# Embedding lookups of two table pairs fetched row by row from SyncE's queue instead of by GpSimd's gathers

### What does this kernel compute?

```python
for W, b in bot:
    x = relu(x @ W.T + b)                                   # 13 -> 512 -> 256 -> 64
E = vmap(lambda tab, ix: tab[ix].sum(axis=1))(emb_tables, sparse_idx)
Tcat = concatenate([x[:, None, :], E], axis=1)              # 27 vectors of 64
Z = einsum('bim,bjm->bij', Tcat, Tcat)
h = concatenate([x, Z[:, li, lj]], axis=1)                  # 64 + 351
for i, (W, b) in enumerate(top):
    h = h @ W.T + b                                         # 415 -> 512 -> 256 -> 1
    h = sigmoid(h) if last else relu(h)
```

### What was edited?

Two of the 163 pairs, pair 4 of groups 9 and 14, are no longer gathered by GpSimd. Their row numbers (2 x 1024 integers, laid out on the host) are loaded into SBUF behind the first span's loads; SyncE reads 32 of them at a time into registers and issues one transfer of 256 bytes for each row, into two buffers of their own. VectorE waits for eight semaphores, one for each table and lookup, before it adds such a pair up. GpSimd's ring counts only its own 161 pairs, and the estimate by which the sums are placed in VectorE's order counts only pairs that GpSimd has done. The loads of table halves for the spans after the first move from SyncE to ScalarE, which issues them at the first unit after the half that frees the buffer.

```diff
+ROWS_BY_SP = ((9, 4), (14, 4))
+ROW_SLOTS = 2
+ROWS_AT_ONCE = 32
...
+    by_sp = {fetches.index(f): e for e, f in enumerate(ROWS_BY_SP)}
+    by_pool = [n for n in range(len(fetches)) if n not in by_sp]
+    pool_before = [sum(1 for n in by_pool if n < m) for m in range(len(fetches) + 1)]
+    lanes_at_once = lanes // ROWS_AT_ONCE
+    rows_per_pair = 2 * lookups * lanes
...
+    def landed_by(us):
+        gathered_pairs = (us - US_HEAD - US_MARGIN) / US_PAIR
+        return max(n for n in range(len(fetches) + 1) if pool_before[n] <= max(0, gathered_pairs))
...
+        row_list = corner[112:113, 0:len(ROWS_BY_SP) * rows_per_pair].bitcast(I32)
...
-            def load_half(k):
-                s, u = uses[k // 2]
-                sp.wait_ge(multiplied, half_end[k - 2])
-                sp.dma_start(table[:, k % 2, :, :].rearrange("p c d -> p (c d)"), split_rows[2 * u + k % 2]
-                             ).then_inc(table_in[k % 2], 16)
+            def fetch_rows(begin, end):
+                for n in range(begin, end):
+                    e, n = divmod(n, rows_per_pair // ROWS_AT_ONCE)
+                    j, a = divmod(n, lanes_at_once)
+                    g, k = ROWS_BY_SP[e]
+                    t, lookup = 2 * k + j // lookups, j % lookups
+                    first = a * ROWS_AT_ONCE
+                    if e >= ROW_SLOTS and n == 0:
+                        sp.wait_ge(summed, fetches.index(ROWS_BY_SP[e - ROW_SLOTS]) + 1)
+                    _, rows = nc.values_load_multi_w_load_instructions(
+                        row_list[:, e * rows_per_pair + n * ROWS_AT_ONCE:e * rows_per_pair + (n + 1) * ROWS_AT_ONCE],
+                        engines=[mybir.EngineType.SP], min_val=0, max_val=rows_per_table - 1,
+                        skip_runtime_bounds_check_because="a lookup is a row of its table, as for the reference")
+                    for lane, row in enumerate(rows):
+                        sp.dma_start(rows_in_place[first + lane:first + lane + 1, e % ROW_SLOTS, j // lookups, lookup, :],
+                                     emb[t, bass.ds(row, 1), :]).then_inc(row_landed[e % ROW_SLOTS][j], 16)
...
-            for n in range(2):
-                sp.wait_ge(split_out[n], 16 * MOST_KEPT)
-            for k in range(first_halves, 2 * len(uses)):
-                load_half(k)
+            sp.dma_start(row_list[:, 0:len(ROWS_BY_SP) * rows_per_pair], row_idx).then_inc(row_idx_in, 16)
+            sp.wait_ge(row_idx_in, 16)
+            fetch_rows(0, len(ROWS_BY_SP) * rows_per_pair // ROWS_AT_ONCE)
...
-            for n, (g, k) in enumerate(fetches):
-                if n == fetch_end[0]:
+            for n, m in enumerate(by_pool):
+                g, k = fetches[m]
+                if m == fetch_end[0]:
                     pool.wait_ge(ids_ready, 2)
                 if n >= FETCH_RING:
-                    pool.wait_ge(summed, n - FETCH_RING + 1)
+                    pool.wait_ge(summed, by_pool[n - FETCH_RING] + 1)
...
+            def load_half(k):
+                s, u = uses[k // 2]
+                if k < first_halves + 2:
+                    act.wait_ge(split_out[k % 2], 16 * MOST_KEPT)
+                act.wait_ge(multiplied, half_end[k - 2])
+                act.dma_start(table[:, k % 2, :, :].rearrange("p c d -> p (c d)"), split_rows[2 * u + k % 2]
+                              ).then_inc(table_in[k % 2], 16)
...
                     if i + 1 < len(steps):
                         copy_counts(blocks * (i + 1) + r)
+                    if r == 0 and i in half_end and first_halves <= half_end.index(i) + 2 < 2 * len(uses):
+                        load_half(half_end.index(i) + 2)
...
+                    if n in by_sp:
+                        e = by_sp[n]
+                        for j in range(2 * lookups):
+                            dve.wait_ge(row_landed[e % ROW_SLOTS][j], 16 * lanes * (e // ROW_SLOTS + 1))
+                        rows = rows_in_place[:, e % ROW_SLOTS, :, :, :]
+                    else:
+                        m = pool_before[n]
+                        dve.wait_ge(gathered[m % FETCH_RING], 16 * 2 * lookups * (m // FETCH_RING + 1))
+                        rows = fetched[:, m % FETCH_RING, :, :, :]
```

More of the change, by code:

```diff
@@ L32, with dlrm_kernel @@
 US_HEAD, US_PAIR, US_SPLIT, US_STEP, US_DENSE, US_MARGIN = 6.0, 10.1, 24.0, 6.3, 22.0, 20.0
-def dlrm_kernel(nc, dense, sparse_idx, kept_idx, emb, kept_rows, bw0, bb0, bw1, bb1, bw2, bb2, tw0x, tw0z, tb0, tw1, tb1,
+def dlrm_kernel(nc, dense, sparse_idx, row_idx, kept_idx, emb, kept_rows, bw0, bb0, bw1, bb1, bw2, bb2, tw0x, tw0z, tb0, tw1, tb1,
                 tw2, tb2, split_rows, out):
@@ L131, in dlrm_kernel @@
     for g in range(groups):
-        at = max(at, US_HEAD + US_PAIR * (fetch_end[g] - 3))
+        at = max(at, US_HEAD + US_PAIR * (pool_before[fetch_end[g]] - 3))
         for stage in range(STAGES):
-            landed = int((at - US_HEAD - US_MARGIN) / US_PAIR)
+            landed = landed_by(at)
             needed = fetch_end[g] - (tables - kept_of[span_of[g]]) // 2 + len(octets[0]) if stage == 0 else fetch_end[g]
-            before = landed_at_stage[-1] if landed_at_stage else int((at - US_HEAD - US_MARGIN) / US_PAIR)
+            before = landed_at_stage[-1] if landed_at_stage else landed_by(at)
             landed_at_stage.append(min(max(min(landed, before + SUMS_AT[stage]), needed, before), len(fetches)))
@@ L157, in dlrm_kernel @@
         fetched = sb("fetched", [P, FETCH_RING, 2, lookups, dim])
+        rows_in_place = sb("rows_in_place", [P, ROW_SLOTS, 2, lookups, dim])
         sums = sb("sums", [P, SUMS_RING, most_fetched // 2, 2, dim])
@@ L217, in dlrm_kernel @@
         gathered = [sem(f"gathered{k}") for k in range(FETCH_RING)]
+        row_idx_in = sem("row_idx_in")
+        row_landed = [[sem(f"row_landed{n}_{j}") for j in range(2 * lookups)] for n in range(ROW_SLOTS)]
         summed = sem("summed")
@@ L534, in sum_lookups @@
                         dve.wait_ge(turned, 2 * (g - SUMS_RING) + 2)
-                    dve.wait_ge(gathered[n % FETCH_RING], 16 * 2 * lookups * (n // FETCH_RING + 1))
-                    dve.tensor_reduce(sums[:, g % SUMS_RING, k, :, :],
-                                      fetched[:, n % FETCH_RING, :, :, :].rearrange("p t l d -> p t d l"),
+                    if n in by_sp:
[7 more added lines that the diff above has]
+                        rows = fetched[:, m % FETCH_RING, :, :, :]
+                    dve.tensor_reduce(sums[:, g % SUMS_RING, k, :, :], rows.rearrange("p t l d -> p t d l"),
                                       AX.X, ALU.add).then_inc(summed, 1)
@@ L642, in _ @@
                     split_parts(k + 1, parts * r // units_per_half, parts * (r + 1) // units_per_half)
-                due = max(summed_to, int(((unit + 1) * US_SPLIT / units_per_half + US_SPLIT - US_MARGIN) / US_PAIR))
+                due = max(summed_to, landed_by((unit + 1) * US_SPLIT / units_per_half + US_SPLIT + US_HEAD))
                 sum_lookups(summed_to, due)
@@ L889 @@
         "sparse_idx": np.asarray(r_sparse_idx),
+        "row_idx": np.stack([np.asarray(r_sparse_idx)[g * P:(g + 1) * P, 2 * k:2 * k + 2].transpose(1, 2, 0)
+                             for g, k in ROWS_BY_SP]).reshape(1, -1),
         "kept_idx": np.asarray(r_sparse_idx)[:, tables - MOST_KEPT:].transpose(0, 2, 1).reshape(-1, P, MOST_KEPT).transpose(1, 2, 0),
```

### What did one profiled run look like?

How to read it: one execution, slowest core, us unless ns; L and a number is a source line. 1 busy time by engine, 2 the same in 40 slices (tenths; PEclk the granted TensorE clock), 3 DMA queues, 4 the chain that set the end, 5 groups by cost and what they waited for, 6 DMA issues and landing times.

```text
span 1664.6 us, 37711 instructions
## 1 busy us (share of the span) xinstructions
PE 1439.1 (86%) x14892; PEld 1105.4 (66%) x14892; DVE 1272.3 (76%) x2308; ACT 1024.0 (62%) x2130; POOL 1235.4 (74%) x1313
## 2 busy tenths in 40 slices
PE   3767777899999989889999999999999998998864
PEld 1434444677777767767777777778777777776754
DVE  6969988688888877686878788787878876768432
ACT  3646655475576576665766758475766757667532
POOL 7777777777777777777777777777777777777772
PEclk9989999999999999999999999999999999999977
DMA  6666665544444434342443344343433444554210
GB/s 179 204 214 216 215 200 173 187 144 143 144 144 144 133 97 141 88 144 86 143 144 104 125 144 144 116 126 131 144 118 111 144 143 143 168 176 144 85 27 9
DMA packets 67271, 232.42 MB, mean 140 GB/s; under 512 B 26030, under 2 KB 37054, under 8 KB 58253
## 3 DMA queue, kind: packets, MB, share of 16 engines
q1 hardware_dynamic: 23044, 157.56, 26.1%
q0 software_dynamic: 41728, 42.81, 12.7%
q10 hardware_dynamic: 2326, 29.64, 4.3%
HBM read 201.01 MB, written 28.91 MB: 138 GB/s over the span
## 4 chain that ended last, share of the span: by engine, by line
POOL 47%; issue 16%; PE 15%; DVE 2%; ACT 1%; DMA 0%; POOLq 0%; DVEq 0%; ACTq 0%
POOL fetched L346 47%; PE kept_ps L691 9%; PE count_ps L673 3%; PE work_ps L775 1%; DVE counts L528 1%; PE work_ps L760 1%; DVE z L593 0%; PE work_ps L805 0%; ACT counts L366 0%; ACT z L436 0%; PE work_ps L783 0%; PE work_ps L743 0%; DVE vec L581 0%; DVE sums L536 0%; PE work_ps L795 0%
## 5 line engine op out<-in xcount | busy, mean ns | idle before, releaser
L346 POOL DMA_INDIRECT fetched<-in_emb,row_ids x1304 | 1233.9, 946 | 398.2 <-issue 394.9
L528 DVE CAST counts<-count_ps 128x784 bf16<-128x784 f32 x720 | 700.5, 973 | 276.9 <-PE count_ps L673 244.9
L366 ACT ACTIVATE counts<-count_ps 128x784 bf16<-128x784 f32 x720 | 592.5, 823 | 489.5 <-PE count_ps L673 476.7
L691 PE MATMUL kept_ps<-table,counts 128*128 128x192 bf16 x8820 | 867.6, 249 | 12.0 <-ACT kept_raw L406 5.9
L691 PEld LDWEIGHTS kept_ps<-table,counts 128*128 128x128 bf16 x8820 | 702.9, 99 | 145.0 <-issue 143.4
L673 PE MATMUL count_ps<-code_mask,lo_mask 32*128 32x392 bf16 x2880 | 257.2, 337 | 88.8 <-DVE counts L528 39.9
L520 DVE TENSOR_SCALAR code_mask<-ramp,kept_code 128x392 bf16<-128x392 f16 x720 | 246.0, 342 | 0.0
L436 ACT ACTIVATE z<-work_ps 32x56 f32<-32x56 f32 x896 | 230.4, 257 | 13.1
L673 PEld LDWEIGHTS count_ps<-code_mask,lo_mask 32*128 32x128 bf16 x2880 | 88.3, 91 | 224.3 <-issue 173.6
L536 DVE TENSOR_REDUCE sums<-fetched 128x128 f32<-128x512 f32 x163 | 166.5, 1031 | 32.0 <-DMA fetched<-in_emb,row_ids 32.0
L775 PE MATMUL work_ps<-z,tw0z_sb 128*128 128x128 f32 x896 | 106.6, 281 | 7.8 <-DVE z L593 7.8
(11 more groups left out here) (62 smaller groups left out, 546.4 us busy)
## 6 DMA issues: line engine op xcount, KB each, us to landing
table<-split_rows SPq DMA_DIRECT2D x56, 2352.0 KB
split_rows<-table ACTq DMA_DIRECT2D x12, 2352.0 KB
fetched<-in_emb,row_ids POOLq DMA_INDIRECT x1304
vec<-in_kept_rows SPq DMA_DIRECT2D x84, 224.0 KB
tw0z_sb<-in_tw0z SPq DMA_DIRECT2D x1, 1792.0 KB
row_ids<-in_sparse_idx SPq DMA_DIRECT2D x1, 660.0 KB, 9.1
bw_sb<-in_bw ACTq DMA_DIRECT2D x1, 512.0 KB
tw_sb<-in_tw SPq DMA_DIRECT2D x1, 512.0 KB
```

What stands on the lines that cost most here:

```text
L346: pool.indirect_dma_start(out=fetched[:, n % FETCH_RING, t, l, :], out_offset=None, in_=emb_rows, in_offset=bass.IndirectOffsetOnAxis(ap=r ...
L366: act.activation(counts_to(v, 0, 2), counts_from(0, 2), ACT.Copy).then_inc(low_copied, 1)
L528: dve.tensor_copy(counts_to(v, 2, 4), counts_from(2, 4)).then_inc(high_copied, 1)
L691: last = pe.matmul(kept_out(at), counts[:, i % 2, c, :], table[:, k % 2, c, :], start=(at % 2 == 0 and h == 0 and c == 0), stop=(h == 1 an ...
```

### How long did it take before?

| | before |
|---|---|
| median of 3 (lowest to highest) | 1668.53 us (1667.84 to 1668.77) |
| the profiled execution's own time | 1666.46 us |
| its span | 1664.6 us |
| TensorE matmul, weight load busy | 86%, 66% |
| VectorE, ScalarE, GpSimd busy | 76%, 62%, 74% |
| mean granted TensorE clock | 0.969 |
| DMA moved, mean rate | 232.42 MB, 140 GB/s |

### Did it help?

Faster: a run takes 1.0% less time than it did.

| | after |
|---|---|
| median of 4 (lowest to highest) | 1650.61 us (1650.05 to 1653.62) |
| kernel before, median of 4 | 1668.65 us (1667.84 to 1669.02) |
| ratio, 95% interval | 0.9899, 0.9887 to 0.9912 |
| the profiled execution's own time, its span | 1650.98 us, 1649.2 us |

The medians lie 18.0 us apart, the two traces only 15.4 us (1664.6 and 1649.2): the profiled execution of the kernel before took 1666.46 us, 2.2 us less than its median.

What follows compares the result with a forecast made beforehand. The prediction took GpSimd's nearly unbroken chain of gathers to bound the kernel. It summed 20 us saved, 2 lost to moved loads and 1 regained by the clock to 19 us, forecasting 1649 us, range 1644 to 1690.

Steps and rivals of the forecast that it cites:

- The mechanism of the prediction: GpSimd's 1304 gathers, one every 1.25 us, bound the kernel; taking sixteen off saves 20.0 us, nearly all reaching the end.
- its sum: Whole kernel: 20 us off GpSimd, less 2 for the moved loads, plus 1 for the clock, makes 19 us gained.
- 20.0 us come off GpSimd: GpSimd's gather queue: the change removes sixteen gathers, 20.0 us.
- TensorE's 20.3 us of waits: TensorE's end: waits of 2.28 and 17.99 us for the last sums, slack letting nearly all the saving through.
- ScalarE's 44 table loads: ScalarE's queue: 44 table loads it now issues, 0.32 us each, 14 us in all; 1 to 3 us reach TensorE.
- a shorter wait gives back about 1 us by a higher clock: Before the last sample group: a shorter wait may give back about 1 us at a higher clock.
- a row may take 0.58 us over both pairs: SyncE's 2048 single-row transfers: limit per row, 0.68 us for the first pair, 0.58 us over both.
- will take 0.4 to 0.55 us: SyncE's row transfers: guessed time per row, from a 0.24 us one-partition issue plus index load and address arithmetic.
- a late pair would stop the whole kernel: VectorE at the second pair's sum: rows too slow, it stands some 145 us, count copies behind it; slower had chance 0.28.
- about 1780 us at 0.65 us a row: SyncE's rows at 0.65 us: second pair whole at 1611 us, kernel about 1780 us; slower had chance 0.28.

### Why was the prediction right, and in which terms not?

The main cause of the gain of 18.0 us (1668.65 to 1650.61 us) is GpSimd's chain of gathers. It ran to 1633.5 us with 3.2 us of waits in all, and everything behind it hung on its last gather; sixteen of its 1304 gathers, 1.25 us each, are gone, and the last one starts at 1614.1 us. The moved table loads alone, with all gathers left on GpSimd, gave 1667.81 us against 1668.42 us (ratio 0.9994, 0.9985 to 1.0004), so at most 2.5 us could be theirs. One pair taken off in place of two gave 1657.65 us, 10.8 us less than before.

The mechanism of the prediction held. That its sum came within 1.6 us of the measured time is luck in part: it took 20 us off the chain, lost 2 us to the moved loads and won 1 us by the clock, where the two traces have 19.4 us off the chain, 2.8 us lost in VectorE's order and 1.2 us lost behind it.

Point by point:

- That 20.0 us come off GpSimd and that TensorE's 20.3 us of waits can take nearly all of it. This held, with one term missing. The last gather came 19.4 us earlier, but TensorE's last transposes of sums only 16.6 us (1637.12 to 1620.51 us). This stretch of the chain of waits in the kernel after shows where 2.8 us went (start, length, what):

```profile
1614.13 0.67 PE work_ps L858 x4
...
1615.45 0.37 ACT vec L503
...
1615.86 1.11 PE work_ps L789 x8
...
1616.99 0.69 DVE vec L627
...
1618.42 1.95 DVE sums L583 x2
...
1620.51 1.31 PE work_ps L789 x5
```

  The last group's first transposes hang on the bottom network through TensorE and ScalarE; then VectorE copies them, and only then, by its fixed order, come the last two sums. TensorE's slack was counted as waits for sums, but part of those waits hid work of VectorE that must follow TensorE's own: the copies, and a second sum that in the kernel before was long made when the last gather landed. With a third pair simply left out, so that GpSimd was done at 1604.3 us, the time stayed at 1651.51 us: the end is now set by this chain.
- That ScalarE's 44 table loads, 0.32 us each, reach TensorE with 1 to 3 us. The count was misread. The kernel before issues 56 such loads, and the row of 25 that was read beforehand covers only 300 to 900 us:

```profile
L301 SPq DMA_DIRECT2D table<-split_rows x56: 319/320/331, 298.6 to 1540.1; - x56
```

  On ScalarE they took 0.326 us each, 18.3 us in all. From the same matmul behind the first span (at 335.1 us before) to the last 25 of the kept work TensorE took 1240.8 us before. With the loads moved it took 1241.6 us with one pair by rows, 1241.7 us with a third pair left out, 1243.2 us with the change and 1243.4 us with all gathers left on GpSimd: 0.8 to 2.6 us more. How much of this is the loads' stays open, since the clock differs too: it was at 0.50 for 17.1 us of this stretch before and with one pair by rows, and for 20.5 us in the other three (from 984 to 990 us the change had 0.72, the kernel before 1.00). As TensorE came out of the first span 0.7 to 2.6 us earlier in all four, the kept work started its last matmuls between 1.8 us earlier and 1.9 us later than before, 0.1 us later with the change.
- That a shorter wait gives back about 1 us by a higher clock. No trace shows this gain: from the last transposes to the end of the span it took 27.5 us before and 28.7 us after, and 27.5 to 27.6 us with the moved loads alone, with one pair by rows and with the third pair left out, behind waits of 18.07, 12.36 and 3.56 us. TensorE's granted clock had been at 0.50, which is 1.2 GHz, while it waited 18 us in the kernel before; over the 56 matmuls of the top network's first layer it was then 0.79, and after the shorter wait 0.69. Windows over the wait before, over just these matmuls before and after, and over them with the third pair left out (stretch, its length, busy time and count of each engine, granted clock, DMA share, GB/s):

```profile
1619.00:1637.00 18.00, 0.13 (x1) 0.00 (x0) 3.43 (x4) 1.32 (x2) 11.81 (x13) 0.50 0.15 25
...
1650.50:1658.60 8.10, 8.10 (x56) 7.93 (x56) 0.00 (x0) 0.00 (x0) 0.00 (x0) 0.79 0.01 2
```

```profile
1633.90:1643.20 9.30, 9.25 (x56) 9.07 (x56) 0.00 (x0) 0.00 (x1) 0.00 (x0) 0.69 0.01 2
```

```profile
1633.50:1641.60 8.10, 8.09 (x56) 7.89 (x56) 0.00 (x0) 0.00 (x0) 0.00 (x0) 0.79 0.01 2
```

  With the third pair left out the wait was just as short and the same matmuls had 0.79 and 8.1 us, so the length of that wait doesn't decide it; what does stays open.
- That a row may take 0.58 us over both pairs, and will take 0.4 to 0.55 us. A row took 0.508 us; the second pair was whole near 1324 us, some 157 us before its sum. This guess decided the case: the issue was read rightly from a one-partition issue (0.24 us, measured 0.225 us), while the other half, reading the row number and working out the address, was in no row. That it stayed under the limit was a guess that came true.
- That a late pair would stop the whole kernel. With the same number of gathers off GpSimd, but for pairs wanted near 586 us while the rows were whole near 801 us, VectorE stood 307.7 us in two waits, TensorE with it, and the kernel took 1961.51 us, 310.9 us more than the changed kernel: the waits come through whole. The prediction's own price for a late pair, about 1780 us at 0.65 us a row, is less than its terms give (1649 and 145 us make 1794 us), and it lies outside the stated range.

The Trainium skill, in its page "GPSIMD Engine Reference", section "Key points", calls GpSimd the only option for indirect DMAs. In these traces too all gathers, 1304 and 1288 of them, are GpSimd's; but the runs show another way to the same rows, a plain transfer for each from SyncE with the row number in a register, at 0.508 us for one row against 1.25 us for a gather of 128. SyncE could afford it here: once its 56 table loads had gone to ScalarE it issued nothing but rows from 281 to 1322 us.

The spans of the two traces (1664.6 and 1649.2 us) differ by 15.4 us, which are 16.6 us at the last transposes less 1.2 us behind them; the medians differ by 18.0 us because the profiled execution of the kernel before was 2.2 us faster than its median, and that of the kernel after 0.4 us slower.

### What carries over to other kernels?

Where one engine's queue of issues runs almost without a stop to the end, look for an idle queue that can take a part of it, even at a much higher price for each row; here that paid as far as the next chain allowed. Count that slack with all that an in-order engine must still do behind the new last event, not only with the waits on the old one. Before moving work to a slower queue, divide the time until each result is wanted by the number of its transfers: here 0.58 us allowed against 0.508 us measured won 18 us, and as many rows, wanted over 400 us sooner, lost 293 us. Give the slower queue the results that are wanted last.

### What did the runs show of the hardware?

- A single-row transfer of 256 bytes, issued from SyncE with its row number read from SBUF into a register, took 0.508 us from one to the next over 2048 of them; the recorded issue is 0.225 us, and reading 32 row numbers into registers took 2.18 us, 0.07 us a row.
- 2048 such transfers, issued beside the table loads and the gathers, cost the gathers nothing that shows: their median stayed at 0.944 us, and the issue between them at 0.30 us.
- The granted clock over the same 56 matmuls differed between traces, 0.69 and 0.79, behind a wait of the same 3.56 us: these 56 matmuls took 9.3 us in the one and 8.1 us in the other.
